# The replicating q load of a lambda-layer kernel, with the rows of its contraction reordered

### What is the reference?

```python
pos = conv(v, emb)                                  # [b, k, v, n], 15x15, k = 16
content_lambda = einsum('bkm,bvm->bkv', softmax(k), v)
content_out  = einsum('bhkn,bkv->bhvn', q, content_lambda)
position_out = einsum('bhkn,bkvn->bhvn', q, pos)
x = x + relu(bn3(conv1x1(relu(bn2(content_out + position_out)))) + gn(x))
```

### What does the change do?

The 48, 48 and 32 rows of the three q parts were ordered copy outside, k inside; now k is outside and the copy inside. The load lists 16 rows first and then 3 or 2 copies of each, at the same bytes. The rows of `emb`, the mask that picks emb's part per row, and the matrix `rep` that replicates the content lambda are laid out in the same order; this is done once, at the start. For it `emb` and `mask` are loaded in three DMAs each, and `rep` is built by three copies of VectorE. The host's arrays are the same.

```diff
@@ -32,6 +32,8 @@
 GN_EPS0 = 1e-5
 BN_EPS = 1e-5
 QPART = DK * HD * UN
+
+PARTS = ((0, 3), (48, 3), (96, 2))
 TWO_PI = 6.283185307179586
 MAGIC = 12582912.0
 
@@ -98,7 +100,7 @@
         pwf = pw[:, :, :].rearrange("p a b -> p (a b)")
         m0 = pwf[:, 0:2048].rearrange("p (c j) -> p c j", c=CC)
         g1 = pwf[:, 2048:4096].rearrange("p (c i) -> p c i", c=CC)
-        stg = pwf[:, 4096:4096 + 4680 + C]
+        stg = pwf[:, 4096:4096 + 5320]
         w1n, w3n = stg[:, 0:512], stg[:, 512:1024]
         wqn, wkvn = stg[0:64, 1024:1152], stg[0:48, 1152:1280]
         embn = stg[:, 1280:1280 + R * R]
@@ -113,6 +115,7 @@
         id_s = stg[:, 2056:2056 + P]
         signn = stg[0:NQ, 2184:2184 + C]
         bnh = stg[:, 1992:2024]
+        repn = stg[0:DK, 5192:5192 + P]
         bn = stg[:, 2024:2056].rearrange("p (a b) -> p a b", a=4)
         w3p = stg[:, 4680:4680 + C]
         ep = stg[:, 2696:2696 + 2 * EC * 16]
@@ -177,7 +180,7 @@
         s_fin = sem("s_fin")
         s_cf = sem("s_cf")
 
-        N_IN = 17
+        N_IN = 17 - 2 + 6
         block = ctx.enter_context(nc.Block())
 
         def wait_each(eng, *waits):
@@ -228,18 +231,24 @@
         @block.sync
         def _(sp):
             for dst, src in ((bn, bnp), (w1n, w1), (w3n.rearrange("p (c v) -> p c v", c=CC),
-                             w3.rearrange("(c p) v -> p c v", p=P)), (wqn, wq), (wkvn, wkv), (embn, emb),
+                             w3.rearrange("(c p) v -> p c v", p=P)), (wqn, wq), (wkvn, wkv),
                              (ang[:, 0:18], qpar), (ang[:, 18:36], qpar), (bits, kbit), (gits, gbit),
-                             (id_s[:, :], ident), (fcw_s[:, :], fcw), (signn, sign)):
+                             (fcw_s[:, :], fcw), (signn, sign)):
                 sp.dma_start(dst, src).then_inc(s_in, 16)
+
+            for lo, n in PARTS:
+                sp.dma_start(embn[lo:lo + DK * n, :], bass.AP(emb.tensor, emb.offset, [[R * R, DK], [0, n], [1, R * R]])
+                             ).then_inc(s_in, 16)
+                sp.dma_start(mask_s[lo:lo + DK * n, :], bass.AP(mask.tensor, mask.offset, [[0, DK], [3 * DK, n], [1, 3]])
+                             ).then_inc(s_in, 16)
 
 
             for h in range(HD):
                 src = bass.AP(bnp.tensor, bnp.offset + h * 32, [[HD * 32, DV], [1, 32]])
                 sp.dma_start(bnh[DV * h:DV * h + DV, :], src).then_inc(s_in, 16)
 
-            for s, dst, src in zip(s_st, (gavg_s, fcb_s, mask_s, rep_s), (gavg, fcb, mask, rep)):
-                sp.dma_start(dst[:, :], src).then_inc(s, 16)
+            for s, dst, src in zip(s_st, (gavg_s[:, :], fcb_s[:, :], repn, id_s[:, :]), (gavg, fcb, rep, ident)):
+                sp.dma_start(dst, src).then_inc(s, 16)
 
             def load_x(b, u):
 
@@ -284,8 +293,8 @@
 
             def q8_load(u, *after):
                 wait_each(sp, *after)
-                for lo, n, part in ((0, 3, 0), (48, 3, 1), (96, 2, 2)):
-                    src = bass.AP(qparts_d.tensor, u * (3 * QPART) + part * QPART, [[0, n], [HD * UN, DK], [1, HD * UN]])
+                for part, (lo, n) in enumerate(PARTS):
+                    src = bass.AP(qparts_d.tensor, u * (3 * QPART) + part * QPART, [[HD * UN, DK], [0, n], [1, HD * UN]])
                     sp.dma_start(q8[lo:lo + DK * n, u % 2, :, :].rearrange("p h n -> p (h n)"), src
                                  ).then_inc(s_q8[u % 2], 16)
 
@@ -755,6 +764,9 @@
             for s in s_st:
                 dve.wait_ge(s, 16)
             v.tensor_copy(sign_s[:, :], signn)
+            for lo, n in PARTS:
+                nl(v.tensor_copy(rep_s[:, lo:lo + DK * n].rearrange("p (k r) -> p k r", r=n),
+                                 repn[:, 0:DK].unsqueeze(2).broadcast_to([DK, DK, n])))
             lk(v.tensor_copy(bn[:, :, 2:3], bnh.rearrange("p (a b) -> p a b", a=4)[:, :, 2:3]))
 
             lk(v.tensor_scalar(ang[:, 0:18], ang[:, 0:18], 0.5, None, ALU.mult))
```

### Where does the old version spend its time?

How to read it: one execution, slowest core, us unless ns; L and a number is a source line. 1 busy time by engine, 2 the same in 40 slices (tenths; PEclk the granted TensorE clock), 3 DMA queues, 4 the chain that set the end, 5 groups by cost and what they waited for, 6 DMA issues and landing times. The chain is left out here.

```text
span 6666.5 us, 222816 instructions
## 1 busy us (share of the span) xinstructions
PE 4951.2 (74%) x92012; PEld 3421.8 (51%) x92012; DVE 2926.1 (44%) x6596; ACT 2696.2 (40%) x4904; POOL 1369.4 (21%) x1097
## 2 busy tenths in 40 slices
PE   4777777777776777777777777777777776777777
PEld 3545555455554555545555555555455554555555
DVE  5444444444444444444444444444444444444443
ACT  1444334343343433334434444333344333433334
POOL 0221122211122111221112211112211122111222
PEclk8888888888898888888888888888888888888888
DMA  3444344443444434444434444344443444434443
GB/s 109 138 133 139 118 145 135 128 147 115 141 138 139 144 118 131 138 144 134 131 122 150 133 136 141 117 144 135 128 148 123 133 140 142 139 117 131 138 125 122
DMA packets 534195, 888.48 MB, mean 133 GB/s; under 512 B 154979, under 2 KB 205283, under 8 KB 533237
## 3 DMA queue, kind: packets, MB, share of 16 engines
q1 hardware_dynamic: 533236, 874.11, 41.9%
HBM read 537.84 MB, written 336.18 MB: 131 GB/s over the span
## 5 line engine op out<-in xcount | busy, mean ns | idle before, releaser
L1091 POOL TENSOR_TENSOR xr<-xr,t 128x512 f32 (+1 forms) x1024 | 1302.2, 1272 | 5119.8 <-DVE t L924 5119.8
L655 ACT ACTIVATE pw<-PB 128x496 f32<-128x496 f32 (+1 forms) x2944 | 1524.1, 589 | 1631.1 <-PE PB L468 1630.3
L922 DVE SCALAR_TENSOR_TENSOR t<-xr,coef,CO 128x512 f32<-128x512 f32 x896 | 668.7, 746 | 1920.0 <-PE CO L422 1847.5
L468 PE MATMUL PB<-q,e 128*128 128x128 bf16 x12288 | 1028.4, 243 | 587.9 <-DMA q<-qparts_d 473.2
L495 PEld LDWEIGHTS VO<-pw,win 128*32 128x32 f32 x65536 | 859.6, 118 | 1106.5 <-issue 1095.7
L468 PEld LDWEIGHTS PB<-q,e 128*128 128x128 bf16 x12288 | 838.9, 110 | 824.3 <-issue 695.1
L495 PE MATMUL VO<-pw,win 128*32 128x48 f32 (+1 forms) x65536 | 1002.7, 215 | 281.9 <-issue 280.6
L432 PE MATMUL CO<-xr,w1s 128*128 (+1 forms) x4096 | 1040.3, 411 | 109.8 <-DVE w1s L902 109.8
L422 PE MATMUL CO<-h,w3t 128*128 128x512 f32 x1792 | 1104.5, 701 | 0.5 <-ACT h L706 0.5
L432 PEld LDWEIGHTS CO<-xr,w1s 128*128 128x128 f32 x4096 | 828.9, 207 | 300.3 <-issue 176.0
L621 ACT ACTIVATE xr<-xr,g (+1 forms) x1024 | 670.4, 714 | 125.6 <-PE CO L432 125.6
(11 more groups left out here) (159 smaller groups left out, 2621.9 us busy)
## 6 DMA issues: line engine op xcount, KB each, us to landing
xr<-in_x SPq DMA_DIRECT2D x256, 1024.0 KB, 9.9
out<-xr SPq DMA_DIRECT2D x256, 1024.0 KB, 11.5
win<-vpad SPq DMA_DIRECT2D x256, 512.0 KB, 6.6
q<-qparts_d SPq DMA_DIRECT2D x512, 192.0 KB
qparts_d<-qp SPq DMA_DIRECT2D x256, 192.0 KB, 4.2
q<-qparts_d SPq DMA_DIRECT2D x256, 128.0 KB
vpad<-vt SPq DMA_DIRECT2D x1024, 16.0 KB
pw<-in_w SPq DMA_DIRECT2D x2, 256.0 KB
```

The costliest lines, as they stand in the source:

```text
L468: last = mm(PB[f % 3][:, oi * P:(oi + 1) * P], e8[:, oy, d0:d0 + P], q8[:, u % 2, :, o * BLK:(o + 1) * BLK], start=True, stop=True)
L655: nc.scalar.activation(dst, src, ACT.Copy).then_inc(s_pa, 1)
L922: link(v.scalar_tensor_tensor(tt, xs(b, u, oc), coef[:, 0, oc:oc + 1], o[:, :], ALU.mult, ALU.add), s_co, n + 3)
L1091: v.tensor_tensor(o, o, t[:, oc % 2, :], ALU.add).then_inc(s_fin, 1)
```

### How long did it take before?

| what | value |
|---|---|
| the profiled execution's own time | 6668.33 us |
| its span | 6666.5 us |
| PE (matmul) busy | 4951.2 us, 74% |
| VectorE busy | 2926.1 us, 44% |
| ScalarE busy | 2696.2 us, 40% |
| GpSimd busy | 1369.4 us, 21% |
| mean TensorE clock granted | 0.849 of full |
| DMA | 888.48 MB, mean 133 GB/s |
| DMA queue of SyncE, share of 16 engines | 41.9% |
| idle before the matmuls of L468 (`p_bank`) | 587.9 us |

### Faster or slower?

Run time went down by 13.9%.

The changed kernel takes 5740.85 us, the median of 4 runs (5728.52 to 5755.23); the kernel before takes 6674.1 us in the runs beside it. The ratio is 0.8605, 95% interval 0.857 to 0.864: 933 us, or 14%, faster. `p_bank`, L468 before, is now L477; the unit's load, L289 before, is L298.

What follows compares the result with a forecast made beforehand. The prediction took the q load on three DMA engines to lie on the path twice, in the first phase and the unit steps; 10, 11 and 2 us a sample, 23 us x 32 = 736 us, from 6670 to about 5930 us, range 5790 to 6180.

Steps and rivals of the forecast that it cites:

- The load on three engines, spread over all sixteen: q-spreading load: DMA share 0.19 read as three of sixteen engines; 16 rows outermost should put all sixteen to work.
- First phase of a sample: Units issued first hold back four small stores, the q store and ScalarE; a faster load saves 10 us a sample.
- Unit steps: TensorE waits 14.8 us a sample for the load; 11 us go, the rest stays, partly by competing 1 MB transfers.
- The clock: After a wait, twelve TensorE matmuls take 1.46 us instead of 0.84; fewer gaps save 2 us a sample.
- The other side: Load queues behind 1 MB transfers and delays them: 1 us more in six loads a sample, 192 us, 6862 us; slower 0.02.

### Why was the prediction wrong in its size?

Main cause: the load that spreads q over the 128 partitions ran on 3 of the 16 DMA engines (its third part on 2), since its outermost list had 3 (2) copies, and now runs on 16. With that list alone put back and all else kept as changed, the kernel takes 6688.4 us, as before the change (6675.73 us beside it); with it, 5740.85 us. It is the length of the list and not its kind: with 3 rows outside and 16 copies of each inside it took 6684.02 us, with 8 rows outside 5810.96 us. The mean share of the DMA engines at the load was 0.19 to 0.20, 0.50 to 0.52 and, with 16 rows, 0.80 to 0.86, and the packets under 512 B rose, against the kernel with the list put back, by one for each further engine of each DMA (4096 with 8 rows, 10240 with 16). The Trainium skill, page "DMA: Bandwidth & Descriptors", section "Rules for kernel authors", says that an outermost dimension of c copies, c under 16, keeps the whole DMA on at most c engines, and advises a multiple of 16 outermost; the shares measured here agree, for 3, 8 and 16.

The forecast was 5930 us, 5790 to 6180: the direction and the way by which the load holds up the kernel were right, and the time lies 49 us below the range. The failed step is the term for TensorE's clock, put at 64 us; TensorE's busy time fell by 239 us. Point by point:

- **The load on three engines, spread over all sixteen.** Right, by the shares above.
- **First phase of a sample: the small stores behind the load issue late, then the q store, then ScalarE; 10 us a sample, 320 us.** Right in place and near in size. The four small stores issue in 2.25 us instead of 10.94. In the two traces TensorE's wait for `h`, the operand of the keys and values, which ScalarE makes late when it has waited for the q store, went from 288.7 to 7.9 us. With the new list for units 0 and 1 only, the two that are loaded in the first phase, the kernel was 374 us faster; its trace has 286 us less idle time of TensorE than that of the kernel before, and 86 us less busy time.
- **Unit steps: TensorE waits 14.8 us a sample for the load; 11 us of them go, 352 us, and the rest stays, for want of time and by contention with the 1 MB transfers.** Near in size, with a misreading in it. The wait for the load fell further than forecast, from 473.2 to 11.2 us in all (14.4 us a sample, 462 us). But some 50 us of it lay in the first phase and not in the unit steps, and other idle time grew. With the new list for units 2 to 7 only, those of the unit steps, the kernel was 536 us faster, and its trace has 379 us less idle time. Where the wait had been longest in the sample shown, the matmuls that need the load now start 4.9 us after its issue, and TensorE waits 0.41 us. The contention did not come: the stores of 1 MB landed in 6.5 us instead of 11.5. They landed in 6.5 us with the new list for units 2 to 7 only as well, and in 11.2 us with the one for units 0 and 1 only, so it was the load in the unit steps that had held them; that they waited behind its rows on the engines that both use is argued, not tested by itself.
- **The clock: 2 us a sample, 64 us.** The step that failed. TensorE's busy time fell by 238.6 us at the same number of matmuls, 7.5 us a sample, and the mean granted clock went from 0.849 to 0.909. The forecast counted only the twelve matmuls behind a wait (1.46 us instead of 0.84). But the work behind them was slow too: in the kernel before, three stretches of one sample, of 4.3 to 4.5 us and right behind gaps of 7.6, 4.9 and 4.2 us, had a granted clock of 0.60, 0.50 and 0.50, that is mostly or wholly the 1.2 GHz level, where the changed kernel's stretch behind a wait of 0.41 us had 1.00. At half clock such a stretch holds about 2 us of loss, an estimate from these rows, and there were several such gaps in each sample. The two partial versions split the busy time: 86 us less with the new list for units 0 and 1, 158 us less with it for units 2 to 7.
- **Given back.** Nothing was forecast here; 41.5 us of other idle time came, 35.3 of it where the matmuls of keys and values now wait 98.1 us for VectorE (62.8 before): the next cause in the line.
- **The sum.** Forecast 320 + 352 + 64 = 736 us. Measured between the two traces: 281 (wait for `h`) + 462 (wait for the load) + 239 (busy time) - 42 (given back) = 940 us. The idle terms together came out near the forecast, 701 against 672 us, partly by luck: the wait for the load fell 110 us further than forecast, and 39 us less on the other wait and the 42 us given back offset most of that. Of the 204 us that the forecast was short, 175 are the clock.
- **The other side: the load, on all engines, queues behind the 1 MB transfers and delays them.** Did not occur: each of the other large transfers landed sooner.

What is not explained: gaps of TensorE in the unit steps for which the profile shows no releaser stay (280.6 us before, 252.2 after, in front of the position matmuls); nothing here was run on them.

### What carries over to other kernels?

For every DMA that replicates or gathers, look at the size of its outermost list and at the DMA share while it is alone under way: here 0.19 meant three engines, at 1 MB under way, and putting a list of 16 rows outermost cost only the order of rows, which the other operand follows once, at the start. The price was not only the load's own wait: the stores issued behind it in program order (10.94 us to issue instead of 2.25) and the 1 MB stores (11.5 us to land instead of 6.5) paid as well. And when a gap in front of TensorE goes, count the slow clock behind it from the granted clock of the stretch, for all matmuls in it and for each gap; here that was a quarter of the gain (239 of 940 us).

### What did the runs show of the hardware that had not been expected?

- SyncE's issue of four stores of 16 KB took 9.9 to 12.0 us behind two units on three engines (the kernel before, and the versions with copies or three rows outermost), 2.3 to 2.4 us behind the same bytes on eight engines and 2.2 to 2.3 us on sixteen. The issuing engine itself was held back; what in the queue holds it was not tested.
- In the stretches shown the rate per engine falls as their number rises: 80 GB/s on three is 27 GB/s each, 182 to 184 on eight 23 each, 195 to 234 on sixteen 12 to 15 each, at a share of 0.80 to 0.86. Going from three to eight engines brought 13.0% of the time, going on to sixteen took that to 14.0%.
- Each further engine of a DMA added one packet under 512 B: 4096 and 10240 in the whole kernel, with 8 and 16 rows outermost. So the number of engines can be read from the packet counts of two pages.
- Listing each row sixteen times in succession (6684.02 us) is neither better nor worse than going through 16 rows for each copy (6688.4 us): both are within 0.3% of the kernel before.
